# Norms folded into weights, direct reads of PSUM banks and a two-way softmax by differences in the last bands of a transformer layer

### What does this kernel compute?

```python
x = _layernorm(x + attention(x))              # 16 heads of 8, softmax over 1,024 keys, ALiBi
ln1 = _ln(x, ln1_weight, ln1_bias)
qkv = (ln1 @ qkv_weight.T)                    # 256 columns: 8 groups of q, q, k, v, 8 wide each
scores = einsum(q, k) / sqrt(8)               # causal over an axis of 2: the first entry sees only itself
h = x + (softmax(scores) @ v) @ proj_weight.T
z = _ln(h, ln2_weight, ln2_bias)
probs = softmax(z @ router_weight)            # 8 experts
top_p, top_i = top_k(probs, 2); top_p /= sum(top_p)
# each token goes to its 2 experts, at most 640 tokens for one, in order of token
moe[token] += top_p * (gelu(z @ w1[e]) @ w2[e])
x = _layernorm(x + h + moe)
```

### What was edited?

From band 3 on (norm 1) and band 2 on (norm 2), TensorE transposes the rows ahead of the norm, with folded weights: the mean is taken out of the weights, the norm's scale multiplied in, and the reciprocal deviation and the bias row are applied by VectorE to the product. Five GpSimd operations, four matmuls (FOLD, in the units) and three ScalarE copies prepare the folded weights once. VectorE reads the banks of PROJECT, QKV and PROJECT2 (bands 3, 4) and of LOGITS and RANK (bands 2 to 4) directly, with no copy by ScalarE. The two-way softmax of bands 3 and 4 takes one difference of keys, and exponentials of two clipped gaps. Routing of bands 2 to 4 takes the two largest logits, and one exponential of their difference. The order of stages in `AT` and `TAIL` is changed, and no stage stands between the last values' products any more.

```diff
-    {RECIP_A: 3, TURN: 3, PROJECT: 4.5, HID: 4.75, STATS0: 4.75, ROOT0: 4.75, X1: 5.25, L1: 6, T1: 6.75, QKV_MM: 7,
-     SCORE: 7.25, EXP2: 7.5, MIX: 7.75},
+    {RECIP_A: 3, TURN: 3, PROJECT: 4.5, HID: 4.5, STATS0: 4.5, ROOT0: 4.5, T1: 5, X1: 5.5, QKV_MM: 5.5, SCORE: 5.75,
+     EXP2: 6.25, MIX: 6.5},
 )
-TAIL_FIRST = ((LOGITS, 2), (ATT_T, 3))
-TAIL = TAIL_FIRST + ((LESS_MAX, 2), (EXP_LOGITS, 2), (PROJECT2, 3), (ROUTE_A, 2), (HID2, 3), (STATS2, 3), (ROOT2, 3),
-                     (ROUTE_B, 2), (X2, 3), (RANK, 2), (T2, 3), (RECIP_A, 4), (TURN, 4), (SLOT, 2), (PROJECT, 4),
-                     (LOGITS, 3), (HID, 4), (STATS0, 4), (ROOT0, 4), (LESS_MAX, 3), (EXP_LOGITS, 3), (X1, 4),
-                     (SCATTER0, 2), (SCATTER1, 2), (ROUTE_A, 3), (L1, 4), (T1, 4), (QKV_MM, 4), (ROUTE_B, 3),
-                     (SCATTER2, 2), (SCORE, 4), (RANK, 3), (SCATTER3, 2), (EXP2, 4), (MIX, 4), (ATT_T, 4), (PROJECT2, 4),
-                     (SLOT, 3), (HID2, 4), (STATS2, 4), (SCATTER0, 3), (ROOT2, 4), (X2, 4), (T2, 4), (SCATTER1, 3),
-                     (LOGITS, 4), (LESS_MAX, 4), (EXP_LOGITS, 4), (ROUTE_A, 4), (ROUTE_B, 4), (RANK, 4), (SLOT, 4),
-                     (SCATTER0, 4), (SCATTER1, 4))
+TAIL_FIRST = ()
+TAIL = TAIL_FIRST + ((LOGITS, 2), (ATT_T, 3), (ROUTE_A, 2), (PROJECT2, 3), (HID2, 3), (STATS2, 3), (ROOT2, 3), (T2, 3),
+                     (ROUTE_B, 2), (EXP_LOGITS, 2), (RANK, 2), (LOGITS, 3), (RECIP_A, 4), (TURN, 4), (PROJECT, 4),
+                     (SLOT, 2), (HID, 4), (T1, 4), (STATS0, 4), (ROOT0, 4), (X2, 3), (QKV_MM, 4), (ROUTE_A, 3),
+                     (SCATTER0, 2), (SCATTER1, 2), (SCORE, 4), (EXP2, 4), (SCATTER2, 2), (MIX, 4), (X1, 4), (ATT_T, 4),
+                     (ROUTE_B, 3), (EXP_LOGITS, 3), (PROJECT2, 4), (RANK, 3), (SCATTER3, 2), (HID2, 4), (STATS2, 4),
+                     (ROOT2, 4), (T2, 4), (X2, 4), (SLOT, 3), (LOGITS, 4), (SCATTER0, 3), (SCATTER1, 3), (ROUTE_A, 4),
+                     (ROUTE_B, 4), (EXP_LOGITS, 4), (RANK, 4), (SLOT, 4), (SCATTER0, 4), (SCATTER1, 4))
...
+def direct(stage, c):
+    return c >= SMALL and stage in (PROJECT, QKV_MM, PROJECT2) or c >= PER_S and stage in (LOGITS, RANK)
...
+                    pool.tensor_scalar(wq_fold, wq_t[:], ln[:, 0:1], None, ALU.mult).then_inc(fold_ready, 1)
...
+                    pool.tensor_tensor(wq_fold, wq_fold, means[:, 0:QKV], ALU.subtract).then_inc(folded, 1)
...
+            def root_of_both(c):
+                mine = (slice(None), chunk(c))
+                pool.wait_ge(var_ready[0], c + 1)
+                pool.tensor_scalar(var_eps[1][mine], mv[0][:, chunk(c), 1], 1.0 + EPS, EPS * EPS, ALU.mult,
+                                   ALU.add).then_inc(var_raised[1], 1)
+                pool.wait_ge(var_raised[1], c + 1)
+                pool.tensor_tensor(rstd[1][mine], var_eps[1][mine], minus_half[:, 0:width(c)],
+                                   ALU.pow).then_inc(rstd_ready[1], 1)
...
+                if stage == FOLD:
+                    pe.wait_ge(fold_ready, 5)
+                    for k, (by_wq, by_router, w_, r_) in enumerate((
+                            (mean_of, mean_of, wq_fold, router_fold[:]), (ln1_rows, ln2_rows, wq_t[:], router[:]))):
+                        out = ring_bank(n + k)
+                        pe.matmul(out[:, 0:QKV], by_wq[:], w_, start=True, stop=True)
+                        mm = pe.matmul(out[:, QKV:QKV + EXPERTS], by_router[:], r_, start=True, stop=True)
...
                 if stage == T1:
-                    pe.wait_ge(l1_ready, c + 1)
+                    if c < SMALL:
+                        pe.wait_ge(l1_ready, c + 1)
+                    else:
+                        pe.wait_ge(hid_ready, c + 1)
...
+                if stage == SCORE and c >= SMALL:
+                    dve.wait_ge(rstd_ready[1], c + 1)
+                    dve.wait_ge(ring_full, LATE_PLACE[QKV_MM, c] + 1)
+                    bank = ps[:, ring_of(LATE_PLACE[QKV_MM, c]), :]
+                    for j, a in enumerate(tiles(c)):
+                        last = dve.scalar_tensor_tensor(out=qkv[:, a, :], in0=bank[:, j * QKV:(j + 1) * QKV],
+                                                        scalar=rstd[1][:, a:a + 1], in1=bias_wq, op0=ALU.mult, op1=ALU.add)
...
+                if stage == ROUTE_B and c >= PER_S:
+                    done(dve.tensor_reduce(top[1][:, 0:w], rest2[:, 0:w], AX.X, ALU.max))
+                    dve.tensor_tensor(top_sum[:, 0:w], top[1][:, 0:w], top[0][:, 0:w], ALU.subtract).then_inc(logit_less_max, 1)
+                    first_of(1, rest2, w)
+                    dve.tensor_tensor(hot_any[:, chunk(c), :], hot[0][:, 0:w], hot[1][:, 0:w], ALU.add).then_inc(hot_ready, 1)
+                if stage == SLOT and c >= PER_S:
+                    dve.wait_ge(exp_ready, c + 1)
+                    done(dve.tensor_scalar(lmax[:, 0:w], lsum[:, 0:w], 1.0, None, ALU.add))
+                    done(dve.reciprocal(row_of[0][:, chunk(c), WEIGHT], lmax[:, 0:w]))
+                    dve.tensor_tensor(row_of[1][:, chunk(c), WEIGHT], lsum[:, 0:w], row_of[0][:, chunk(c), WEIGHT], ALU.mult)
```

More of the change, by code:

```diff
@@ L78 @@
  STATS2, ROOT2, X2, T2, LOGITS, LESS_MAX, EXP_LOGITS, ROUTE_A, ROUTE_B, RANK, SLOT, SCATTER0, SCATTER1, SCATTER2,
- SCATTER3) = range(32)
-STAGES = SCATTER3 + 1
-ENTRIES = (PROJECT, T1, QKV_MM, ATT_T, PROJECT2, T2, LOGITS, RANK)
+ SCATTER3, FOLD) = range(33)
+STAGES = FOLD + 1
+ENTRIES = (PROJECT, T1, QKV_MM, ATT_T, PROJECT2, T2, LOGITS, RANK, FOLD)
 FIRST_AT = {RECIP_A: 3, RECIP_B: 4, TURN: 5, PROJECT: 6, HID: 6, STATS0: 6, ROOT0: 7, X1: 7, L1: 9, T1: 10, QKV_MM: 11,
@@ L88 @@
 AT = (
-    FIRST_AT,
+    {**FIRST_AT, FOLD: 25},
     FIRST_AT,
     {RECIP_A: 3, RECIP_B: 4, TURN: 5, PROJECT: 6, HID: 6, STATS0: 6, ROOT0: 7, X1: 7, L1: 9, T1: 10, QKV_MM: 11,
-     SCORE: 11.5, EXP2: 12.25, MIX: 12.5, ATT_T: 13.5, PROJECT2: 14, HID2: 14, STATS2: 14.25, ROOT2: 14.25, X2: 14.5,
-     T2: 15.5},
-    {RECIP_A: 3, TURN: 3, PROJECT: 4.5, HID: 4.75, STATS0: 4.75, ROOT0: 4.75, X1: 5.25, L1: 6, T1: 6.75, QKV_MM: 7,
-     SCORE: 7.25, EXP2: 7.5, MIX: 7.75},
-)
-TAIL_FIRST = ((LOGITS, 2), (ATT_T, 3))
@@ L120, in entries @@
 def entries(stage, c):
-    return SPANS[c][1] // 2 if stage == QKV_MM else 1
+    return 2 if stage == FOLD else SPANS[c][1] // 2 if stage == QKV_MM else 1
+def direct(stage, c):
+    return c >= SMALL and stage in (PROJECT, QKV_MM, PROJECT2) or c >= PER_S and stage in (LOGITS, RANK)
 def hooks(half, places=range(4)):
@@ L159, with reads_by @@
 EXP_PLACE, LATE_PLACE, WIDE = ring_places()
+DIRECT = {n: entry for entry, n in LATE_PLACE.items() if direct(*entry)}
+def reads_by(n):
+    return sum(1 for k in range(n) if k not in DIRECT)
 def ring_of(n):
@@ L229, in body @@
         wo_order_last = w_nat[:, 0, :]
+        bias_wq = w_nat[:, 1:3, :].rearrange("p a d -> p (a d)")
         bias_all = sb("bias_all", [P, H, 3, DH])
@@ L260, in body @@
         prod, mix = prod_mix[:, 0], prod_mix[:, 1]
+        less, weighed = (a.rearrange("p b t d -> p (b t d)")[:, 0:2 * D].rearrange("p (b d) -> p b d", b=2)
+                         for a in (mix, prod))
         row_of = [sb(f"row_of{k}", [P, NT, XW]) for k in range(TOP)]
@@ L269, in body @@
         sc_max, sc_sum = sb("sc_max", [P, TC, H]), sb("sc_sum", [P, TC, H])
+        gap = sc_sum[:].rearrange("p b h -> p (b h)")
+        gaps, sc_e2 = (a[:].rearrange("p b t h -> p (b t h)")[:, 0:2 * TC * H // 2].rearrange("p (t x) -> p t x", t=2)
+                       for a in (sc, sc_e))
         logit_in, logit = sb("logit_in", [P, TC, EXPERTS]), sb("logit", [P, TC, EXPERTS])
@@ L684, in fetch @@
                     pool.dma_start(to_row[:], t["c_to_row"]).then_inc(small_loaded, 16)
+                if m == 12:
+                    pool.wait_ge(late_kept, 6)
+                    pool.memset(mean_of[:], 1.0 / D).then_inc(fold_ready, 1)
+                    pool.tensor_copy(ln1_rows[:], ln[:, 1:2].broadcast_to([D, P])).then_inc(fold_ready, 1)
+                    pool.tensor_copy(ln2_rows[:], ln[:, 3:4].broadcast_to([D, P])).then_inc(fold_ready, 1)
+                    pool.tensor_scalar(wq_fold, wq_t[:], ln[:, 0:1], None, ALU.mult).then_inc(fold_ready, 1)
+                    pool.tensor_scalar(router_fold[:], router[:], ln[:, 2:3], None, ALU.mult).then_inc(fold_ready, 1)
+                if m == 22:
+                    pool.wait_ge(fold_ready, 5)
+                    pool.wait_ge(ring_read, reads_by(LATE_PLACE[FOLD, 0]) + 2)
+                    pool.tensor_tensor(wq_fold, wq_fold, means[:, 0:QKV], ALU.subtract).then_inc(folded, 1)
+                    pool.tensor_tensor(router_fold[:], router_fold[:], means[:, QKV:], ALU.subtract).then_inc(folded, 1)
                 if m in (2, 3):
@@ L744, in late @@
                                        ALU.add).then_inc(hid_ready, 1)
-                if stage == ROOT0:
+                if stage == ROOT0 and c < SMALL:
                     inverse_root(0, 0, c)
                     root_of_normed(c)
```

(118 more changed lines are left out.)

51 lines of the change are left out of this document (39 added, 12 removed).

### What did one profiled run look like?

How to read it: one execution, slowest core, us unless ns; L and a number is a source line. 1 busy time by engine, 2 the same in 40 slices (tenths; PEclk the granted TensorE clock), 3 DMA queues, 4 the chain that set the end, 5 groups by cost and what they waited for, 6 DMA issues and landing times.

```text
span 622.3 us, 11854 instructions
## 1 busy us (share of the span) xinstructions
PE 527.8 (85%) x4498; PEld 297.1 (48%) x4498; DVE 405.9 (65%) x703; ACT 345.3 (55%) x679; POOL 215.6 (35%) x401
## 2 busy tenths in 40 slices
PE   5679999999999999989999998999873308999920
PEld 4234444444444544434454555556542206888720
DVE  2687877787888677798868689876747421322217
ACT  3245766676767677666777676677761111322404
POOL 5736453211225124115603302540123730446440
PEclk9797999999999999999999999999995557999975
DMA  7532342322322223222132331100000101534124
GB/s 156 141 99 78 77 121 75 104 87 90 105 82 72 101 67 109 65 81 69 56 76 69 91 100 30 45 16 27 20 1 17 39 26 51 141 103 118 49 79 144
DMA packets 49192, 47.88 MB, mean 77 GB/s; under 512 B 13252, under 2 KB 38710, under 8 KB 49137
## 3 DMA queue, kind: packets, MB, share of 16 engines
q1 hardware_dynamic: 40800, 31.93, 18.9%
q0 software_dynamic: 5488, 12.73, 6.8%
q10 hardware_dynamic: 2848, 2.49, 1.3%
HBM read 31.67 MB, written 16.06 MB: 77 GB/s over the span
## 4 chain that ended last, share of the span: by engine, by line
PE 67%; DVE 13%; issue 7%; DMA 7%; ACT 3%; POOL 2%; SPq 1%; ACTq 0%; POOLq 0%; DVEq 0%
PE ps L897 32%; PE ps L944 16%; DVE row_max L1349 6%; PE ps L1080 5%; PE ps L1092 5%; PE ps L899 4%; ACT probs L1197 2%; POOL xd L784 2%; DMA max_dram<-max_turned 2%; DMA k_stacks<-k_dram 1%; PE ps L970 1%; DMA k_dram<-k_late 1%; DVE x_tok L1558 1%; DMA w_nat<-in_qkv_w 1%; DVE heads L1402 1%
## 5 line engine op out<-in xcount | busy, mean ns | idle before, releaser
L1349 DVE TENSOR_REDUCE row_max<-ps 128x1 f32<-128x1024 f32 x256 | 297.1, 1211 | 90.3 <-PE ps L897 46.9
L1197 ACT ACTIVATE probs<-ps 128x512 f32<-128x512 f32 x512 | 268.1, 607 | 89.9 <-PE ps L899 47.7
L897 PE MATMUL ps<-k_stacks,q_stacks 96*128 96x512 bf16 x448 | 145.9, 391 | 14.1 <-DMA k_stacks<-k_late 5.1
L897 PE MATMUL ps<-q_stacks,k_stacks 99*128 99x512 bf16 (+1 forms) x512 | 142.5, 355 | 0.9 <-ACT probs L1197 0.7
L944 PE MATMUL ps<-probs,v_unit 128*32 128x256 f32 x2048 | 124.0, 382 | 0.0
L899 PE MATMUL ps<-distance,slope_eye 128*128 128x128 bf16 x512 | 110.9, 222 | 0.0
L944 PEld LDWEIGHTS ps<-probs,v_unit 128*32 128x32 f32 x2048 | 59.9, 109 | 51.4 <-issue 10.2
L897 PEld LDWEIGHTS ps<-k_stacks,q_stacks 96*128 96x128 bf16 x448 | 39.5, 100 | 84.3 <-DVE row_max L1349 28.6
L897 PEld LDWEIGHTS ps<-q_stacks,k_stacks 99*128 99x128 bf16 x512 | 48.5, 98 | 42.1 <-ACT probs L1197 12.5
L899 PEld LDWEIGHTS ps<-distance,slope_eye 128*128 128x128 bf16 x512 | 50.6, 99 | 26.0 <-issue 2.6
L1270 ACT ACTIVATE probs<-ps 128x640 f32<-128x640 f32 x32 | 22.5, 703 | 63.2 <-PE ps L1080 62.2
(11 more groups left out here) (195 smaller groups left out, 447.9 us busy)
## 6 DMA issues: line engine op xcount, KB each, us to landing
k_stacks<-k_dram SPq DMA_DIRECT2D x46, 144.0 KB
q_stacks<-q_dram SPq DMA_DIRECT2D x46, 72.0 KB
w<-in_w SPq DMA_DIRECT2D x12, 256.0 KB
xd<-blank POOLq DMA_DIRECT2D x8, 325.0 KB, 2.8
probs<-xd SPq DMA_DIRECT2D x8, 325.0 KB
k_stacks<-in_c_alibi_k SPq DMA_DIRECT2D x24, 96.0 KB
out_dram<-out_t SPq DMA_DIRECT2D x16, 128.0 KB
yt<-zeros POOLq DMA_DIRECT2D x4, 512.0 KB, 3.0
```

The lines of the kernel that those rows point to most:

```text
L897: mm = pe.matmul(out, lhs, rhs, start=True, stop=at is None)
L1197: act.activation(probs[:, k % KEPT, HALF * e:HALF * (e + 1)], ps[:, ring_of(n), :], ACT.Exp).then_inc(ring_read, 1)
L1349: dve.tensor_reduce(row_max[:, m % 2, i:i + 1], max_pair(k).rearrange("p a n -> p (a n)"), AX.X, ALU.max).then_inc(mx_used, 1)
```

### What were the times without the change?

| | us |
| --- | --- |
| median of three runs | 621.65 |
| the profiled execution: its time, its span | 624.08, 622.3 |
| ScalarE copies and scalings of a 2-tile band: PROJECT, L1 (two), T1, QKV, PROJECT2, T2 | 0.37, 0.69, 0.56, 0.58, 0.37, 0.56 |
| DVE small operation of routing | 0.15 to 0.22 |
| one indirect scatter, with the gap to the next | 1.28 |

### Faster or slower?

Faster: a run takes 1.6% less time than it did.

The kernel takes 611.51 us (median of four runs, 609.65 to 614.59) against 621.6 us before. The ratio is 0.984, with a 95% interval of 0.982 to 0.987, so it is faster by some 10 us. The profiled execution took 611.53 us with a span of 609.5 us.

A forecast was written before the change was run, and what follows sets the result against it. TensorE was taken to bound up to about 455 us, then a chain between engines with none full. The last scatter 9.6 us earlier, with FOLD (0.7 us), gave about 9 us: 612.7 us, range 609.0 to 617.5.

The forecast's parts named there:

- the last scatter: Behind the units, the start of GpSimd's last scatter: forecast near 499.5 us, 9.6 us earlier than before.
- The folding's cost: Four small matmuls and three copies added in the TensorE-bound part up to about 455 us: 0.7 us allowed.
- The end of the units: First gain: the last value products should end some 4.5 us earlier, by a removed wait and fewer ScalarE copies and scalings.
- a wait of the value products: Last value products wait behind the transposition of band 3's mixed values, 461.98 to 464.88: 2.9 us, removed by the new order.
- The strongest way to the other side: Band 3's earlier hooks make TensorE wait, later roots hold GpSimd's scatters; time near 624 us; chance of slower 0.05.
- Behind the units: Second gain: band 4's chain from reciprocal to slots, 31.9 us before, loses copies and small operations until GpSimd limits it.
- the reciprocal of band 4: Behind the units, after band 4's heads: forecast to start near 468 us in place of 472.6.
- The distance from the first scatter to band 4's root: On GpSimd behind the units: first scatter placed near 476 us, band 4's root near 487.
- the pace of 1.28 us: GpSimd's time per scatter after band 4's root: eight, with root 1.0 and row copies 1.1, about 12.5 us.
- GpSimd becomes the limit: Behind the units, GpSimd bounds band 4's shortened chain: eight scatters of band 2 filled it from 480.8 to 494.4 us before.

### Why was the prediction right, and where its steps were off?

**The main cause.** The kernel became faster (0.984) mainly since two chains were shortened that other engines waited on. First, in the last units, TensorE transposes band 3's rows without waiting for their norm, so that these stages could be moved earlier: the stretch from band 3's reciprocal to the last copy of the attention's output went from 29.8 to 23.8 us. Putting that one wait back for band 3, in the new kernel, cost 5.25 us of the 6.0 and gave 617.6 us (0.990). Second, behind the units, fewer steps lie between band 4's reciprocal and its slots, so that GpSimd's scatters hardly wait: from the first scatter to the last 23.4 us in place of 28.3. The new work in the old order already has 24.1 there, while the old work with band 4's root moved forward has 29.4. Neither the order nor the work does all of it: the order fitted to the old work gave 627.5 us (1.008), the work in the old order 616.2 us (0.990). How much of the second gain comes from the direct reads, the softmax by differences or the routing is not shown, as no run takes them apart.

**The total** was forecast at 612.7 us, within 609.0 to 617.5; it is 611.5. The steps were less exact than the sum, and that it came so close is in part luck: the last scatter was forecast 9.6 us earlier and came 11.8 us earlier, counted from band 3's reciprocal, and the folding in front of that cost 1.35 us more than allowed.

**The folding's cost** was allowed at 0.7 us and is 2.05 us, nearly three times as much, the most mis-sized term by ratio. Its matmuls and weight loads stand in TensorE's order with no gap to hide in (value products end about 306.4, the next scores begin at 307.7), and ScalarE's three copies stand ahead of the next exponentials, on which TensorE then waits (all engines, start us, us, instruction):

```profile
304.50 1.93 PE L1004 MATMUL ps<-probs,v_unit 128*32 128x256 f32 x32
...
306.37 0.70 PE L1025 MATMUL ps<-wq_nat,wo_order 128*128 128x256 f32 x2
306.90 0.28 PE L1026 MATMUL ps<-router_fold,wo_order 128*128 128x8 f32 x2
...
307.22 0.38 ACT L1319 COPY qkv<-ps 128x264 f32<-128x264 f32 x1 [1.81 <-PE ps L1026]
...
307.70 0.38 PE L944 MATMUL ps<-k_stacks,q_stacks 96*128 96x512 bf16 x1
...
310.02 0.39 PE L944 MATMUL ps<-q_stacks,k_stacks 99*128 99x512 bf16 x1 [0.53 <-ACT probs L1277]
```

**The end of the units** was forecast to come 4.5 us earlier: 2.9 for a wait of the value products that the new order removes, and the rest for ScalarE's copies. It came 6.0 us earlier. The 2.9 was sized well: with only that step of the order made in the kernel before, the copy came 2.86 us earlier. But VectorE's routing took 1.2 us back, and that kernel gained at most 0.6%. The rest was put down to the wrong thing, ScalarE's saved copies: with all the new work in the old order the units ended 1.1 us later than before. TensorE's way around the norm, together with the earlier stages, made the difference, and the prediction did not name this. The two sizes do not add up, as putting the norm's wait back takes 5.25 of the 6.0 us although nothing stands between the last value products. The prediction also said that the change hardly acts up to 455 us and that the clock stands at 0.50 from there on. The norm's wait acts at 440 us, and the granted clock before the change is 1.00 up to 464 us; up to there a wait can cost more than its length, as the clock falls behind it.

**The strongest way to the other side**, that the earlier hooks make TensorE wait in the last units and the time ends near 624 us, is what the order does without the fold: TensorE stood 6.55 us and the kernel took 627.5 us. It was a real danger, and taking the norm out of TensorE's way is what removed it: with the norm's wait put back the stretch grew by 5.25 us.

**Behind the units** the reciprocal of band 4 was placed near 468 us and came at 464.0; counted from band 3's reciprocal it is 7.0 us earlier and not 4.6, for the 1.5 us above and 1.1 us between the heads' last copy and the reciprocal, where VectorE is now through with band 2's shorter routing when the heads land (the new work in the old order gains the same there). Band 4 loses five of ScalarE's copies (both projections, QKV, logits, ranks) and not the four that were counted. The distance from the first scatter to band 4's root was forecast at 11 us and is 10.05. From there to the last scatter's start 12.5 us were forecast and 13.4 measured. The forecast counted the pace of 1.28 us eight times, where eight scatters have seven steps from the first start to the last, so its own terms give 11.1 us; it left out two waits of GpSimd, 0.71 us for VectorE's rows and 1.35 us for band 3's slots, which now stand behind the root. The prediction also took the scatters that held the root back before the change for band 2's eight; those end at 491.05, and the two behind them, up to 494.4, are band 3's. The new order moves these two behind the root. That GpSimd becomes the limit there holds: 3.0 us of added wait on TensorE in band 4 moved the last scatter by 0.9 us, and the time was the same (0.982).

**The direct reads** were taken to be free for VectorE, and the one operation that reads a bank in the new kernel and a copy in the old bears this out: the sum of rows takes 0.42 us from the bank (band 4) and 0.43 us from the copy. The Trainium skill, VectorE: DVE Perf Modes, section "The perf-mode tier table", gives f32 operations on two tensors the same rate from either memory, and the trace agrees. What was not foreseen is that a bank read by VectorE is held until VectorE comes to it. In the old order this made TensorE stand 1.23 us, with the granted clock at 0.50 behind it.

### What carries over to other kernels?

An order can only be moved forward as far as the longest dependency in it allows: shorten the chain first (here by moving a norm behind its product) and then move the stage, and try both together, since each alone can be worth a part, nothing, or a loss. In a kernel whose engines run in program order, price a wait by where it stands: 3.2 us added to TensorE where it bounds cost 5.25 us, as the clock was low behind it, and 3.0 us added where GpSimd bounds cost 0.9 us. One-time preparation put into the bounding engine's stream costs its matmuls, its weight loads and the wait behind its copies: here 2.05 us.

### What did the runs show of the hardware?

A stand-still of TensorE in an otherwise dense stretch cost more than its length. With the wait for band 3's norm put back, TensorE stood 3.80 us in place of 0.58, so 3.2 us were added. The granted clock was 0.50 from 444 to 448 us, 0.77 up to 452 and 1.00 from there, against 1.00 all along without the wait, and the stretch grew by 5.25 us. Of the two levels of 1.2 and 2.4 GHz, 0.50 is the lower. The Trainium skill, TensorE: Matmul & The Clock Gate, part 1, says that the low clock is the resting state and that activity releases it, and the trace agrees: it came back from 0.50 to 1.00 while TensorE worked on. The length of the last gap alone does not tell what follows. In the kernel with the new work in the old order a gap of 1.23 us was followed by a granted clock of 0.50. In the kernel before, the clock was 1.00 behind gaps of 1.01 us (at 448.8 us) and 1.10 us (at 455.6 us), and behind one of 1.32 us (at 464.4 us) 16 value products still took 1.07 us, as at full clock.

With band 3's slots and first scatters put back ahead of band 4's root, ScalarE was released 3.9 us and VectorE 4.8 us after the matmuls that they waited for show as done, both at 485.8 us; VectorE had reached its wait only at 482.4 us. In the kernel after, ScalarE's copy of band 4's last transposition likewise begins at 482.20, 2.3 us after the transposition shows as done, but is hidden there by GpSimd's root at 482.43. What holds the release stays open.
